# Attention plus expert layer: overflow table in eight groups, 128-row transposes, 104 warm-up products, and three weight splits moved ahead of the first expert block

## The edit

The 30 operations of `find_extras` are cut in eight functions, which VectorE runs after chunk 0 of blocks 2 to 9, one in each. Block 0's down-weights and block 1's up-weights are split (four casts on ScalarE, four subtractions on VectorE) before block 0's rows are split, and no longer inside block 0. The rows' transposes always take 128 rows; GpSimd clears the last piece of `x_in` once, so that what is not loaded is zero. `keep_warm` runs 13 rounds of eight products, where it ran 8.

```diff
@@ gpsimd of the attention stage
         last_scatter(NT - 2)
+        experts.clear_rows(pool)
         last_rows_of(NT - 1)
@@ expert_stage
+    def clear_rows(pool):
+
+        pool.wait_ge(pv_done, 2 * NT)
+        nc.gpsimd.memset(x_in[:, :, Q - 1, :], 0.0).then_inc(rows_clear, 1)
+
@@ sync
         sp.wait_ge(pv_done, 2 * NT)
+        sp.wait_ge(rows_clear, 1)
         sp.wait_ge(scattered, 16 * TOPK * NT)
@@ scalar
         nc.scalar.activation(warm[:, :], ident2[:, 0:1], ACT.Gelu)
+        for k in range(DC):
+            up_high(act, 1, 1, k, 0)
+        for piece in range(PIECES):
+            down_high(0, 0, piece, 0)
         x_high(0, 0)
...
-                if c < 2:
+                if c < 2 and s > 0:
                     down_high(s, s % 2, c, s // 2)
-                if c in (3, 5) and s < E - 1:
+                if c in (3, 5) and 0 < s < E - 1:
                     up_high(act, s + 1, 1 - s % 2, c // 2 - 1, (s + 1) // 2)
@@ vector: find_extras is cut, its operations and their order stay
-        def find_extras():
+        def rooms_of_experts():
...
+        def room_steps():
...
+        def count_extras():
...
+        def order_extras():
...
+        def experts_of_extras():
...
+        def rooms_of_extras():
...
+        def turns_of_extras():
...
+        def rows_of_extras():
...
+        for k in range(DC):
+            up_low(dve, 1, 1, k)
+        for piece in range(PIECES):
+            down_low(0, 0, piece)
         x_low(0, 0)

         for s in range(E):
             for c in range(HC):
                 split_hidden(s, s % 2, c)
-                if c in (1, 2):
+                if c in (1, 2) and s > 0:
                     down_low(s, s % 2, c - 1)
-                if c == 3 and s == 0:
-                    find_extras()
-                if c in (3, 5) and s < E - 1:
+                if c == 0 and s == 2:
+                    rooms_of_experts()
...
+                if c == 0 and s == 9:
+                    rows_of_extras()
+                if c in (3, 5) and 0 < s < E - 1:
                     up_low(dve, s + 1, 1 - s % 2, c // 2 - 1)
@@ tensor
-                for q, (at, rows) in enumerate(pieces(s if isinstance(s, int) else E)):
-                    last = nc.tensor.transpose(xt_ps[k][:, at:at + rows], x_in[0:rows, i, q, k * P:k * P + P],
-                                               ident2[0:rows, 0:rows])
+                for q, (at, _) in enumerate(pieces(s if isinstance(s, int) else E)):
+                    last = nc.tensor.transpose(xt_ps[k][:, at:at + P], x_in[:, i, q, k * P:k * P + P], ident2[:, :])
...
-        keep_warm(8)
+        keep_warm(13)
         transpose_rows(0, 0, loads_to(0))
```

More of the change, by code:

```diff
@@ L1042, in attention_stage @@
     return Programs(sync, gpsimd, scalar, vector, tensor)
-FirstSteps = namedtuple("FirstSteps", "load_biases load_weights split_up_high split_up_low order_consts")
+FirstSteps = namedtuple("FirstSteps", "load_biases load_weights split_up_high split_up_low order_consts clear_rows")
 def expert_stage(nc, ctx, shared, x1, w1, b1, w2, b2, slots_x, block_rows, region):
@@ L1159, in expert_stage @@
     order_step, order_consts, turns_ready = sem("order_step"), sem("order_consts"), sem("turns_ready")
+    rows_clear = sem("rows_clear")
     step, table_ready, pool_waited = sem("step"), sem("table_ready"), sem("pool_waited2")
@@ L1530, in vector @@
                 split_hidden(s, s % 2, c)
-                if c in (1, 2):
+                if c in (1, 2) and s > 0:
                     down_low(s, s % 2, c - 1)
-                if c == 3 and s == 0:
-                    find_extras()
-                if c in (3, 5) and s < E - 1:
+                if c == 0 and s == 2:
+                    rooms_of_experts()
+                if c == 0 and s == 3:
+                    room_steps()
+                if c == 0 and s == 4:
+                    count_extras()
+                if c == 0 and s == 5:
+                    order_extras()
+                if c == 0 and s == 6:
+                    experts_of_extras()
+                if c == 0 and s == 7:
+                    rooms_of_extras()
+                if c == 0 and s == 8:
+                    turns_of_extras()
+                if c == 0 and s == 9:
+                    rows_of_extras()
+                if c in (3, 5) and 0 < s < E - 1:
                     up_low(dve, s + 1, 1 - s % 2, c // 2 - 1)
@@ L1634, in tensor @@
         extras(pe, extra)
-    return FirstSteps(load_biases, load_weights, split_up_high, split_up_low, order_consts_made), Programs(sync, gpsimd, scalar, vector, tensor)
+    return FirstSteps(load_biases, load_weights, split_up_high, split_up_low, order_consts_made, clear_rows), Programs(sync, gpsimd, scalar, vector, tensor)
 def layer(nc, x, adj, x2, v, wg, bg, w1, b1, w2, b2, out):
```

## What the kernel has to compute

```python
x = x + gnn(layernorm(x), x2, v, adj)     # 8 heads, 2048 rows, masked softmax, 256 wide
y = layernorm(x)
w, idx = top_k(y @ Wg + bg, 2); w = softmax(w)
for e in range(16):                       # exact gelu
    h = gelu(y @ W1[e] + b1[e])           # 256 -> 1024
    out += combine[:, e] * (h @ W2[e] + b2[e])
return x + out
```

## Baseline

| | |
|---|---|
| time, median of 3 runs | 853.19 us (852.85 to 854.11) |
| the profiled execution's own time | 853.65 us, its span 851.9 us |
| busy share of the span | TensorE 93%, VectorE 79%, ScalarE 77%, GpSimd 36% |
| TensorE's first row transposes of block 0 | start 591.13 us, 1.82 us for six, after 4.35 us idle |
| TensorE's first up-product of block 0 | start 594.08 us |
| last up-product of block 0 | start 604.38 us, 0.31 us |
| granted clock, 595 to 600 us, and 600 to 605 us | 0.69, and 1.00 |
| 640 to 820 us | TensorE busy without a gap in each stretch looked at |
| VectorE from 680 to 700 us, and 700 to 720 us | 13.99 us, and 16.07 us busy |
| GpSimd idle ahead of the last tile's rows | 3.84 us |

### Profiler output for the unedited kernel

How to read it: one execution, slowest core, us unless ns; L and a number is a source line. 1 busy time by engine, 2 the same in 40 slices (tenths; PEclk the granted TensorE clock), 3 DMA queues, 4 the chain that set the end, 5 groups by cost and what they waited for, 6 DMA issues and landing times. The chain is left out here.

```text
span 851.9 us, 24434 instructions
## 1 busy us (share of the span) xinstructions
PE 791.9 (93%) x8846; PEld 690.6 (81%) x8846; DVE 673.8 (79%) x1488; ACT 657.7 (77%) x1047; POOL 304.3 (36%) x673
## 2 busy tenths in 40 slices
PE   5799999999999999999999999975499999999992
PEld 4578888888888888888888888864499999999992
DVE  6888888888888888888888888864877677787870
ACT  5499998998899899899989889951366676768751
POOL 6211225335334244344254252233005334354342
PEclk9899999999999999999999999997799999999997
DMA  9921202112012022022021020063245566677621
GB/s 292 274 61 28 45 2 58 36 24 57 27 34 57 21 39 58 14 47 58 3 57 41 20 57 27 2 229 120 58 160 139 145 185 182 175 201 234 180 43 21
DMA packets 54645, 74.76 MB, mean 88 GB/s; under 512 B 4732, under 2 KB 47356, under 8 KB 54524
## 3 DMA queue, kind: packets, MB, share of 16 engines
q1 hardware_dynamic: 45372, 56.34, 20.9%
q0 software_dynamic: 9152, 16.85, 12.0%
HBM read 65.68 MB, written 16.37 MB: 96 GB/s over the span
## 5 line engine op out<-in xcount | busy, mean ns | idle before, releaser
L907 PE MATMUL ps<-ident,scores 128*128 128x128 f32 x2048 | 275.6, 278 | 2.8 <-DVE probsT L820 1.4
L907 PEld LDWEIGHTS ps<-ident,scores 128*128 128x128 f32 x2048 | 227.0, 141 | 53.5 <-ACT probsT L498 20.4
L498 ACT COPY probsT<-ps 128x512 f32<-128x512 f32 x384 | 212.4, 588 | 59.5 <-PE ps L907 59.5
L472 ACT ACTIVATE scores<-scores,row_min 128x2048 f32<-128x2048 f32 x127 | 256.1, 2017 | 1.6 <-DVE row_min L705 1.6
L705 DVE CUSTOM_DVE_ANT_0 scores<-ps,mask,row_min 128x1024 f32<-128x1024 f32 x128 | 164.3, 1284 | 31.3 <-DVE row_min L683 20.8
L683 DVE CUSTOM_DVE_ANT_0 scores<-ps,mask 128x1024 f32<-128x1024 f32 x128 | 156.5, 1223 | 35.8 <-PE ps L890 32.9
L890 PE MATMUL ps<-keysT,queriesT 96*128 96x512 f32 x512 | 156.0, 422 | 5.7 <-issue 2.4
L926 PE MATMUL ps<-probsT,values 128*32 128x128 f32 x4096 | 137.9, 276 | 0.8 <-DVE outT L827 0.8
L1339 POOL DMA_INDIRECT out<-y_sb,ids x43 | 77.9, 1811 | 136.0 <-ACT y_sb L1399 123.2
L926 PEld LDWEIGHTS ps<-probsT,values 128*32 128x32 f32 x4096 | 104.2, 109 | 21.8 <-issue 21.8
L1382 ACT ACTIVATE hid<-ps,b1T 128x256 f32<-128x256 f32 (+8 forms) x128 | 64.2, 502 | 53.7 <-PE ps L1575 37.1
(11 more groups left out here) (226 smaller groups left out, 1072.0 us busy)
## 6 DMA issues: line engine op xcount, KB each, us to landing
w_raw<-in_L_ffn_W SPq DMA_DIRECT2D x32, 1024.0 KB, 6.9
mask<-in_adj POOLq DMA_DIRECT2D x16, 512.0 KB, 6.3
slots_x<-probsT SPq DMA_DIRECT2D x16, 260.0 KB, 7.3
x_in_sb<-slots_x SPq DMA_DIRECT2D x16, 260.0 KB, 2.9
scores<-in_L_gnn_x SPq DMA_DIRECT2D x4, 512.0 KB, 7.7
x_q<-in_x SPq DMA_DIRECT2D x16, 128.0 KB, 2.2
probsT<-in_x SPq DMA_DIRECT2D x1, 2048.0 KB, 14.6
values<-in_L_gnn_v SPq DMA_DIRECT2D x1, 2048.0 KB, 18.5
```

What stands on the lines that cost most here:

```text
L472: nc.scalar.activation(buf, buf, ACT.Exp, bias=row_min[:, 1, g % 4:g % 4 + 1], scale=-1.0, accum_out=row_sum[:, bass.ds(t * H + g, 1)]).th ...
L498: nc.scalar.copy(probsT[:, g, BPG * grp:BPG * grp + BPG, :], t_ps[grp % 2][:, :].rearrange("p (c n) -> p c n", n=P)).then_inc(act_ev, 1)
L907: last = nc.tensor.transpose(t_ps[grp % 2][:, i * P:i * P + P], scores[:, h % SM, m:m + P], ident[:, :])
```

## Timing with the edit

The edit saved 2.4% of the run time.

| | before | after |
|---|---|---|
| time, median | 853.12 us (4 runs) | 833.08 us (4 runs, 832.66 to 833.78) |
| ratio, with its 95% interval | | 0.9764 [0.9747, 0.9781] |
| span of the profiled execution | 851.9 us | 831.1 us |
| TensorE waits for block 1's low up-weights | 10.67 us | none |
| six row transposes inside a block, start to next product | 1.07 us (656.69 to 657.76) | 0.57 us (639.24 to 639.81) |

What follows compares the result with a forecast made beforehand. TensorE, busy without a gap from block 1 on, was taken to bound the kernel, so its earlier losses move the end: 10.7 + 1.4 + 1.8 + 0.7 + 0.6 - 0.5 = 14.7 us, giving 838.5 us, between 836.5 and 841.8.

Steps and rivals of the forecast that it cites:

- The wait of 10.7 us in front of block 1 goes whole: Before block 1: with the table moved and up-weights split in the gap, TensorE's whole wait for low up-weights goes, 10.7 us.
- The half clock behind it costs 1.4 us: Block 1's first 12 products: starts 0.26 us apart and not 0.15 after the wait; this 1.4 us goes too.
- The clock holds ahead of block 0, and 3.1 us are gained there (1.8 + 0.7 + 0.6): Forty more warm-up products hold the clock: block 0's products gain 1.8 us, transposes 0.7; waits beside its splits, 0.6, go.
- The splits in the gap cost nothing: Ahead of block 0: four splits take 4.6 us of VectorE from 586.3 us, rows come at 592.5 us; no cost.
- The table's eight groups cost 0.5 us: The table's groups, at most 1.3 us, fall in blocks where VectorE has slack; 0.5 us allowed as loss.
- The wider transposes I count as zero: The rows' transposes, made wider by the change, were counted as neither gain nor loss: zero.

Runs made afterwards that it cites:

- the third: Changed kernel with last pieces as plain products of 128 data rows and only the identity's first 64 to 8 columns: 842.78 us, ratio 0.9878.

## Review

### Why the prediction was right on the wait and wrong on the sum

The measured outcome, 853.12 to 833.08 us, has one main cause: TensorE no longer waits 10.67 us in front of block 1, and the half clock behind that wait, 1.5 us, is gone. The time came out below the forecast range because a second gain, about 5.3 us from transposes that always take 128 rows, had been put at zero. The table of overflow rows held VectorE for 7.9 us in block 0, and block 1's weight splits queued behind it. With the table alone regrouped the kernel took 843.66 us, and the wait was 2.19 us; with the splits alone moved it took 848.72 us, and the wait was 6.25 us. With both, there is no wait.

Point by point:

- **The wait of 10.7 us in front of block 1 goes whole: right.** There is none in the trace after.
- **The half clock behind it costs 1.4 us: right.** The way from block 1's first product to block 0's finished result is 1.99 us shorter, of which 0.5 us are one group of transposes.
- **The clock holds ahead of block 0, and 3.1 us are gained there (1.8 + 0.7 + 0.6): right in direction, too large, and in part luck.** The granted clock is 1.00 from 590 us on. From the start of block 0's transposes to its last product the kernel is 3.42 us shorter, but about 1.0 us of that belongs to the transposes of two blocks, so some 2.5 us remain against 3.1. With 8 rounds of warm-up products instead of 13 the kernel took 835.00 us, only 1.9 us more, and in two of three variants with 13 rounds, which differ from the changed kernel only in how the last pieces are transposed, the clock fell all the same: there TensorE was idle for 1.37 and 0.96 us ahead of the transposes, while it held after 1.69 us here and after 1.39 us in the third. That warm-up products end near the transposes is not enough to hold it, and what decides it stays open.
- **The splits in the gap cost nothing: right.** VectorE does them from 586.01 us and is idle again, for 0.89 us, when the rows' low parts come at 591.52 us. Clearing the last piece of the rows took GpSimd 0.55 us at 574.78 us, and it was still idle for 3.29 us before its next work.
- **The table's eight groups cost 0.5 us: wrong by that 0.5.** With the table alone regrouped, the eight blocks concerned took 121.41 us, against 121.42 before.
- **"The wider transposes I count as zero": this is the step that failed.** They are worth 0.48 us in each block with a partial last piece. The stretch of eight blocks' time in which the rows of blocks 3 to 10 are transposed went from 121.42 to 117.56 us, 3.86 us in all, and nothing else in it got shorter: with the partial pieces put back it was 121.40 us again, and the whole kernel took 839.43 us. With the same partial pieces merely ordered side by side it was 118.90 us, and the kernel took 835.60 us. At 0.48 us a block, an estimate from that figure, blocks 0, 1 and 2 give 1.4 us more, about 5.3 us for the eleven.

This term, put at zero and measured at about 5.3 us, is as large as the miss, 20.0 us against 14.7. That the two agree so closely is partly chance. The two profiled executions lie 20.8 us apart, 6.1 above the forecast: 5.3 from the transposes, 0.5 because the table's groups cost nothing, 0.7 from an earlier start that lies within the scatter of single profiles, 0.2 more from the wait and the clock behind it, and 0.6 less than forecast ahead of and in block 0.

The price stood in the trace before. TensorE was "busy without a gap" there, and so I took its blocks to be as short as their work. But six transposes of at most 128 columns took 1.07 us, 0.18 us each, while a product of 320 columns has a pitch, the time from one start to the next, of 0.15 us. The busy time of TensorE rests on modelled ends, which covered the stop. The weight loads show it, here around the transposes of block 4's rows in the kernel before (timeline of TensorE's weight loads; the row of three is one load of 56 rows and two of 128):

```profile
656.54 0.28 PEld L1563 LDWEIGHTS ps<-ident,x_in_sb 128*128 128x128 f32 x2
657.00 0.40 PEld L1563 LDWEIGHTS ps<-ident,x_in_sb 56*128 56x128 f32 x3 [0.17 <-issue]
657.56 0.14 PEld L1563 LDWEIGHTS ps<-ident,x_in_sb 56*128 56x128 f32 x1 [0.17 <-issue]
```

Each change from 128 rows to 56 leaves 0.17 us of idle by "issue". These two stops are 0.34 of the 0.50 us between the groups before and after; where the rest falls is not shown. The transposes of the results, six of 128 rows each, two of them with 64 columns only, took 0.57 us in the same kernel and had no stop. The Trainium skill ("TensorEngine Tiling (Array Packing)", Key Properties) says that a change of the tiling mode empties TensorE: "Mode switching requires drain". The trace agrees as far as it goes: the stop stands at the change from 128 rows to fewer and goes with it. That such a piece counts as another mode is not shown by a run here.

### What to carry to other kernels

When an engine is busy from end to end, compare the pitch of its instructions by shape before calling its time fixed: a last tile of fewer rows can cost more than a full one, and padding it with zeros can be cheaper (0.48 us a block here). If such tiles must stay, put them side by side. A chain of small operations that nobody waits for belongs where its engine has slack, in pieces shorter than the slack. And the queue behind it has to be looked at as a whole: here, moving the weight splits out from behind the table left a wait of 6.25 us for the rows' low parts, which stood there too.

### What the runs showed of the hardware beyond that

One GpSimd operation became almost nine times as long, off the path. The timeline of GpSimd, kernel before:

```profile
586.31 0.30 POOL L1301 MEMSET tri<- 1x256 f32 x1
586.69 0.51 POOL L1303 TENSOR_SCALAR_AFFINE_SELECT tri<-tri 1x256 f32<-1x256 f32 x1
```

and kernel after:

```profile
586.15 0.30 POOL L1309 MEMSET tri<- 1x256 f32 x1
586.52 4.48 POOL L1311 TENSOR_SCALAR_AFFINE_SELECT tri<-tri 1x256 f32<-1x256 f32 x1
```

VectorE's four subtractions of two SBUF operands run from 586.01 to about 590.6 us in the kernel after. The operation took 4.49 us too where the splits alone were moved, and 0.51 us where only the table was. The Trainium skill ("SBUF — State Buffer", Who interferes with whom) says that a VectorE instruction with two SBUF inputs contends with a GpSimd instruction that reads SBUF, and not with one that only writes it. The trace agrees: the operation that reads took 4.48 us in place of 0.51, and the memset, which only writes, its 0.30. Here GpSimd's reading of the rows' numbers and weights began at 592.23 us, and at 591.35 before, although the rows had come 0.66 us earlier. The load of block 2's rows waited 1.4 us for it, and no product waited for that load. In a kernel whose GpSimd stands on the path, splits moved into a gap could be paid there; no run here shows it.
